# A two-layer graph kernel on one core: the input comes in a second time, features first, and is normalised in that layout; every engine's order is written anew

## The chip, the core and the metric

The kernel runs on one core of a Trainium2 chip. A core has five engines that work through queues of their own and wait for each other by semaphores: TensorE (PE in the profile; PEld is its weight loads), VectorE (DVE), ScalarE (ACT), GpSimd (POOL) and SyncE (SP), which here issues all transfers between HBM and the on-chip memory. TensorE writes to PSUM, of which there are eight banks. The metric is the device time of one execution in microseconds; the times shown are the median of three runs.

## The reference

32 graphs of 256 nodes with 256 features go through two layers. The adjacency is the same for all of them.

```python
def _layernorm(x, axis=-1, eps=1e-05):
    m = jnp.mean(x, axis=axis, keepdims=True)
    v = jnp.var(x, axis=axis, keepdims=True)
    return (x - m) / jnp.sqrt(v + eps)

# x: (32, 256, 256) float32, adj: (256, 256) int32
def _L0_gnn_ref(h, adj, Wq, bq, Wk, bk, Wv, bv, Wo, bo): 
    q = split_heads(h @ Wq.T + bq)
    k = split_heads(h @ Wk.T + bk)
    v = split_heads(h @ Wv.T + bv)
    scores = jnp.einsum('bhqd,bhkd->bhqk', q, k) * scale
    scores = jnp.where((adj == 0)[None, None, :, :], -jnp.inf, scores)
    attn = jax.nn.softmax(scores, axis=-1)
    out = jnp.einsum('bhqk,bhkd->bhqd', attn, v)
    out = out.transpose(0, 2, 1, 3).reshape(b, n, D_MODEL)
    return out @ Wo.T + bo

def _L1_gnn_ref(x, adj, W, b):
    Wi, Wj = (W[:, :Din], W[:, Din:])
    mi = jnp.einsum('bkd,od->bko', x, Wi)
    mj = jnp.einsum('bkd,od->bko', x, Wj)
    deg = adj.astype(x.dtype).sum(axis=1)
    return deg[None, :, None] * (mi + b) + jnp.einsum('ij,bjo->bio', a, mj)

h = jnp.maximum(_layernorm(x, axis=-1), 0.0)
x = x + _L0_gnn_ref(h, adj, ...)
h = jnp.maximum(_layernorm(x, axis=-1), 0.0)
x = x + _L1_gnn_ref(h, adj, ...)
```

## The kernel before

One graph is the unit of work: its 256 nodes are two tiles of 128 partitions (TT = 2), its 256 features two tiles as well (FC = 2). Products in 32-bit precision are split: an operand is kept as a rounded high part and a rest (`..._hi` on ScalarE, `..._lo` on VectorE), and a product is three passes over high and low parts.

A graph goes through these tasks. SP loads X (`load_x`); VectorE takes mean and variance of each node (`statistics_1`: two bn_stats, two bn_aggr, and the addition of epsilon); GpSimd takes the power -0.5 (`rsqrt_1`) and normalises node by node (`norm_1`, result XN). TensorE turns XN to features first (`turn_input`, four transposes), ScalarE and VectorE apply the relu and split the result into HT (`input_hi`, `input_lo`). TensorE then projects (`project_q`, `project_k`, `project_v`), multiplies scores of four heads at a time (`scores` c = 0 and c = 1), VectorE adds the mask and takes row minima (`row_minima` of head 0 to 7, one custom instruction for each node tile), ScalarE takes exponentials (`exps`), TensorE turns the probabilities two heads at a time (`turn_probs` u = 0 to 3), ScalarE copies them out of PSUM (`copy_probs`), TensorE weighs (`weigh`) and turns the reciprocal denominators (`turn_denominators`), VectorE multiplies (`normalise`). `project_out` multiplies by Wo, `add_input` adds the residual XB, which SP loads a second time (`load_residual`). The second layer repeats the normalisation (`statistics_2`, `rsqrt_2`, `norm_2`, `turn_hidden`, `hidden_hi`, `hidden_lo`), multiplies (`neighbours` with w_j, `own` with w_i, `aggregate` with the adjacency), adds (`add_own`, `add_aggregate`) and SP stores OUT.

The work is a software pipeline. Each engine has a function `step(at)` that lists its tasks in the order in which it runs them; `at(k)` is the graph that lies k steps ahead of (or, below zero, behind) the step's own number. So in one step an engine works on up to five graphs. Steps run from -3 to 35; 20 of them, from 8 to 27, are a hardware loop over pairs, the others are written out. Tiles of one graph exist twice (buffers 0 and 1), the probabilities and exponentials once. PSUM banks are shared by tasks by a fixed list, and `bank_read` makes TensorE wait until the last reader of a bank is done. SP, like the others, works in order: a transfer whose wait isn't met holds back those behind it.

Before TensorE's first task 24 products of zeros run. The initial loads (two inputs, the weights, the adjacency, the bias rows) stand ahead of SP's first step.

## Time and profile before

| | |
|---|---|
| median of three runs | 604.23 us (603.69 to 604.68) |
| the profiled execution: time | 603.57 us |
| its span on the core | 601.3 us, granted clock 0.985 on average |
| TensorE busy | 576.9 us, 96% of the span |
| ScalarE, VectorE, GpSimd busy | 510.1, 497.9 and 328.4 us |
| transfers | 28.33 MB, 47 GB/s over the span |

The time of an execution is a little longer than the span, in which the first and the last instruction lie. Busy time counts the instructions of an engine without its waits. TensorE's matmuls are pipelined and their ends are modelled, so a group can seem to overlap the next; the start of a group to the start of the next is the better measure. A line such as L570 can be that of a helper that several tasks use; the tile names tell them apart.

### The profile page before, as it was taken

To read this page: it belongs to the slowest core of one execution; us is meant where nothing else is said; L and a number is where in the kernel's file an instruction comes from. 1 tells how busy PE (TensorE), PEld (TensorE's weight loads), DVE (VectorE), ACT (ScalarE), POOL (GpSimd) and SP (SyncE) were. 2 spreads that over 40 slices of the span, in tenths; PEclk is the share of its full clock that TensorE was granted. 3 is DMA by queue.
4 is the path that set the end of the run, shared out by engine and by line. 5 is a ranking of instruction groups with operands and counts; after the bars stand their busy time and mean duration, and the time that the engine had idled before them with its cause. 6 is when DMAs were issued, how large, how long until landed. Compare 5 with 4: busy or idle time off the path is not lost.

```text
span 601.3 us, 22103 instructions
## 1 busy us (share of the span) xinstructions
PE 576.9 (96%) x7600; PEld 504.6 (84%) x7600; DVE 497.9 (83%) x1871; ACT 510.1 (85%) x1447; POOL 328.4 (55%) x293
## 2 busy tenths in 40 slices
PE   7679999999999999999999999999999999999965
PEld 7658899888889988888988888898888889988854
DVE  5878888988888898888889888888988888888841
ACT  2699888998888899888889988889998888899840
POOL 5236655556656555665645566665556666553451
PEclk9899999999999999999999999999999999999996
DMA  7110111111111101111110111111011111100110
GB/s 235 42 37 20 39 54 55 34 40 56 52 38 49 52 27 42 52 52 37 50 52 25 45 52 52 36 52 52 22 47 52 55 38 53 38 19 20 38 37 35
DMA packets 28685, 28.33 MB, mean 47 GB/s; under 512 B 1760, under 2 KB 28512, under 8 KB 28640
## 3 DMA queue, kind: packets, MB, share of 16 engines
q1 hardware_dynamic: 28640, 27.73, 14.9%
q8 instruction: 28, 0.46, 0.3%
q14 instruction: 17, 0.14, 0.1%
HBM read 19.34 MB, written 8.39 MB: 46 GB/s over the span
## 4 chain that ended last, share of the span: by engine, by line
PE 92%; DVE 3%; issue 1%; DMA 1%; ACT 1%; SPq 0%; POOL 0%; POOLq 0%; DVEq 0%
PE banks L570 31%; PE banks L563 16%; PE banks L647 12%; PE banks L660 11%; PE banks L625 10%; PE banks L577 5%; PE banks L705 5%; PE banks L669 3%; DMA adj_both<-in_adjacency 1%; ACT PR L290 1%; DVE K L393 0%; DVE SM L382 0%; DVE bn L399 0%; DVE X L495 0%; POOLq L32 0%
## 5 line engine op out<-in xcount | busy, mean ns | idle before, releaser
L290 ACT ACTIVATE PR<-SM,MN 128x256 f32<-128x256 f32 x512 | 252.9, 504 | 0.0
L382 DVE CUSTOM_DVE_ANT_0 SM<-banks,mask 128x256 f32<-128x256 f32 x512 | 185.7, 419 | 18.5 <-PE banks L625 18.4
L299 ACT ACTIVATE PT<-banks 128x1024 f32<-128x1024 f32 x128 | 124.2, 1026 | 14.9 <-PE banks L647 12.5
L256 POOL TENSOR_TENSOR X1B<-X,deg_bias 128x512 f32<-128x512 f32 x32 | 41.2, 1288 | 127.6 <-DVE X L495 127.6
L290 ACT ACTIVATION_READ_ACCUMULATOR PR<-SM,MN 128x1 f32 x512 | 100.6, 196 | 0.0
L233 POOL TENSOR_TENSOR OT<-OF,OT 128x512 fp32r<-128x512 f32 x32 | 41.3, 1290 | 98.9 <-ACT OT L336 98.9
L246 POOL TENSOR_SCALAR XN<-X,mv,rs 128x256 f32<-128x256 f32 x64 | 82.1, 1287 | 8.1 <-POOL rs L238 8.1
L647 PE MATMUL banks<-idn,PR 64*128 64x64 f32 x2048 | 79.4, 226 | 0.1
L220 POOL TENSOR_SCALAR XN<-X,mv,rs 128x256 f32<-128x256 f32 x64 | 78.7, 1237 | 0.7 <-POOL rs L212 0.7
L647 PEld LDWEIGHTS banks<-idn,PR 64*128 64x128 f32 x2048 | 69.8, 138 | 10.7 <-issue 5.7
L625 PEld LDWEIGHTS banks<-K,Q 32*128 32x128 f32 x1536 | 50.6, 186 | 22.2 <-issue 15.2
L625 PE MATMUL banks<-K,Q 32*128 32x256 f32 x1536 | 63.6, 296 | 4.9 <-issue 3.0
L660 PE MATMUL banks<-PT,V 128*32 128x256 f32 x1024 | 68.3, 385 | 0.0
L563 PEld LDWEIGHTS banks<-HT,w_q 128*128 128x128 f32 x384 | 46.7, 191 | 15.1 <-issue 15.1
L570 PE MATMUL banks<-w_v,HT 128*128 128x256 f32 x384 | 53.5, 287 | 2.4 <-DVE w_v L444 2.4
L563 PE MATMUL banks<-HT,w_q 128*128 128x256 f32 x384 | 53.1, 288 | 2.3 <-DVE HT L388 2.3
L570 PE MATMUL banks<-w_j,GT 128*128 128x256 f32 x384 | 52.2, 286 | 1.6 <-DVE GT L388 1.4
L399 DVE BATCH_NORM_STATS2 bn<-X 128x6 f32<-128x256 f32 x128 | 48.0, 417 | 5.6 <-DMA X<-in_x 4.5
L570 PE MATMUL banks<-w_o,OT 128*128 128x256 f32 x384 | 50.6, 281 | 1.4 <-issue 1.4
L570 PE MATMUL banks<-w_i,GT 128*128 128x256 f32 x384 | 51.9, 285 | 0.0
L330 ACT ACTIVATE RS<-banks 128x512 f32<-128x512 f32 x32 | 19.1, 598 | 38.4 <-PE banks L669 38.4
L570 PEld LDWEIGHTS banks<-w_j,GT 128*128 128x128 f32 x384 | 48.7, 192 | 2.9 <-DVE GT L388 2.2
(64 smaller groups left out, 1012.7 us busy)
## 6 DMA issues: line engine op xcount, KB each, us to landing
X<-in_x SPq DMA_DIRECT2D x32, 256.0 KB, 2.7
XB<-in_x SPq DMA_DIRECT2D x32, 256.0 KB, 2.9
out<-OUT SPq DMA_DIRECT2D x32, 256.0 KB, 2.1
other_raw<-in_other_weights SPq DMA_DIRECT2D x1, 1024.0 KB, 7.5
qk_raw<-in_qk_weights SPq DMA_DIRECT2D x1, 512.0 KB, 3.9
adj_both<-in_adjacency SPq DMA_DIRECT2D x1, 512.0 KB, 6.3
rows<-in_bias_rows SPq DMA_DIRECT2D x1, 384.0 KB, 9.1
idn<-in_ident SPq DMA_DIRECT2D x1, 64.0 KB, 3.8
```

The source lines that it names most:

```text
L220: last = pool.tensor_scalar(XN[p][:, t], X[p][:, t], mv1[p][:, t, 0:1], rs1[p][:, t:t + 1], ALU.subtract, ALU.mult)
L233: pool.tensor_tensor(OT[p][:, 1], OF[p][:], OT[p][:, 0].bitcast(F32), ALU.subtract).then_inc(ot_ok, 1)
L246: last = pool.tensor_scalar(XN2[p][:, t], X1[p][:, t], mv2[p][:, t, 0:1], rs2[p][:, t:t + 1], ALU.subtract, ALU.mult)
L290: last = act.activation(PR[:, h, t], SM[:, h, t], ACT.Exp, scale=-1.0, bias=MN[p][:, h, t:t + 1], accum_out=DEN[p][:, h, t:t + 1])
L299: act.activation(PT[:, 2 * u:2 * u + 2].rearrange("p h k (t g i) -> p g (h k t) i", t=TT, g=2), T_ps[u].rearrange("p g h (m i) -> p g (h m ...
L382: last = dve.tensor_tensor_reduce(out=SM[:, h, t], in0=S_ps[h][:, t], in1=mask[:, t], scale=1.0, scalar=3e38, op0=ALU.add, op1=ALU.min, ac ...
L399: last = dve.bn_stats(bn[p][:, t], src[p][:, t])
L563: last = pe.matmul(dst[:, c], w[:, u, k, P * c:P * c + P], src[:, v, k], start=(n == 0), stop=(n == FC * len(PASSES) - 1))
L570: last = pe.matmul(dst[:, t], src[:, u, k, P * t:P * t + P], w[:, v, k], start=(n == 0), stop=(n == FC * len(PASSES) - 1))
L625: last = pe.matmul(S_ps[HC * c + a][:, t], Q[p][rows_a, u, c, P * t:P * t + P], K[p][rows_a, v, c], start=(i == 0), stop=(i == len(PASSES) ...
L647: last = pe.transpose(T_ps[u][:, g, h % 2, at_col:at_col + P // 2], PR[rows_g, h, t, P * k:P * k + P], idn[rows_g, rows_g])
L660: last = pe.matmul(O_ps[HD * a:HD * a + HD, c], V[p][:, k, HD * h:HD * h + HD], PT[:, h, k], start=(k == 0), stop=(k == TT - 1))
```

## The change

The host hands the input over a second time, turned (`x_turned`, features first). SP loads it (`load_turned`, tile XT). The statistics still come from X with nodes on partitions; GpSimd now adds epsilon and takes the power into mv1 itself, and SP writes the means and the reciprocal deviations of a graph to HBM (`store_statistics`, two stores of 128x2 numbers) and reads them back spread over all partitions (`spread_statistics`, tile ROWS, 128x512). GpSimd subtracts and multiplies in the turned layout (`centre_1`, `scale_1`, tile XNT), and `input_hi` and `input_lo` read XNT in place of a PSUM bank. TensorE's `turn_input` is gone; `turn_denominators` stays. The addition of epsilon leaves VectorE in both layers. PT is laid out as the turns leave it in PSUM, and `weigh` reads it in runs of 64. Two semaphores are raised once for a group of matmuls in place of once a matmul. The order of every engine is new, and so are the banks and their waits.

```diff
@@ SP: load_x, and its step
-                wait(sp, xn1_ok, n - 1)
+                wait(sp, dve_bn1, n - 1)
                 sp.dma_start(X[p][:], x_t[n]).then_inc(x_loaded[p], N_DMA)
+            def load_turned(n, half, p, early=False):
...
+                wait(sp, xc1_ok, n - 1)
+                stand_alone(sp, sp_passed)
+                sp.dma_start(XT[p][:], xT_t[n]).then_inc(xt_loaded[p], N_DMA)
+
+            def store_statistics(n, half, p):
+                sp.wait_ge(rs1_ok, n + 1)
+                stand_alone(sp, sp_passed)
+
+                wait(sp, rows_spread[p], N_DMA * half)
+                for s in range(2):
+                    sp.dma_start(x_rows[p][s].rearrange("(t q) -> q t", q=P), mv1[p][:, :, s],
+                                 allow_slow_non_contiguous=True).then_inc(rows_stored[p], N_DMA)
+
+            def spread_statistics(n, half, p):
+                sp.wait_ge(rows_stored[p], 2 * N_DMA * (half + 1))
+                stand_alone(sp, sp_passed)
+
+                wait(sp, xn1_ok, n - 1)
+                sp.dma_start(ROWS[p][:], x_rows[p].rearrange("(a s) q -> a s q", a=1).to_broadcast([P, 2, N])
+                             ).then_inc(rows_spread[p], N_DMA)
...
             def step(at):
+                run(store_statistics, at(+1))
+                run(load_turned, at(+1))
+                run(load_residual, at(-1))
+                run(spread_statistics, at(+1))
                 run(store, at(-4))
-                run(load_residual, at(-2))
                 run(load_x, at(+3))
@@ GpSimd
             def rsqrt_1(n, half, p):
                 pool.wait_ge(st1_ok, n + 1)
-                pool.tensor_tensor(rs1[p][:], ve1[p][:], minus_half[:], ALU.pow).then_inc(rs1_ok, 1)
...
+                pool.tensor_scalar(ve1[p][:], mv1[p][:, :, 1], LN_EPS, None, ALU.add).then_inc(ve1_ok, 1)
+                pool.wait_ge(ve1_ok, n + 1)
+                pool.tensor_tensor(mv1[p][:, :, 1], ve1[p][:], minus_half[:], ALU.pow).then_inc(rs1_ok, 1)
+
+            def centre_1(n, half, p):
+                pool.wait_ge(rows_spread[p], N_DMA * (half + 1))
+                pool.wait_ge(xt_loaded[p], N_DMA * (half + 1))
+
+                wait(pool, ht_ok, n - 1)
+                pool.tensor_tensor(XNT[p][:], XT[p][:], ROWS[p][:, 0:1].to_broadcast([P, FC, N]), ALU.subtract
+                                   ).then_inc(xc1_ok, 1)
+
+            def scale_1(n, half, p):
+                pool.wait_ge(xc1_ok, n + 1)
+                pool.tensor_tensor(XNT[p][:], XNT[p][:], ROWS[p][:, 1:2].to_broadcast([P, FC, N]), ALU.mult
+                                   ).then_inc(xn1_ok, 1)
...
             def step(at):
-                run(rsqrt_2, at(-4))
                 run(norm_2, at(-4))
-                run(rsqrt_1, at(+0))
-                run(add_out_bias, at(-3))
-                run(norm_1, at(+0))
+                run(rsqrt_1, at(+1))
+                run(centre_1, at(+0))
+                run(add_deg_bias, at(-4))
+                run(scale_1, at(+0))
+                run(add_out_bias, at(-2))
                 run(attended_lo, at(-3))
-                run(add_deg_bias, at(-3))
+                run(rsqrt_2, at(-3))
@@ VectorE
             def step(at):
+                run(row_minima, at(-2), 3)
                 run(denominators, at(-3))
-                run(k_lo, at(-2))
-                run(copy_v, at(-2))
-                run(row_minima, at(-2), 0)
-                run(row_minima, at(-2), 1)
-                run(row_minima, at(-2), 2)
-                run(input_lo, at(-1))
-                run(row_minima, at(-2), 3)
+                run(statistics_1, at(+2))
                 run(hidden_lo, at(-4))
+                run(normalise, at(-3))
                 run(row_minima, at(-2), 4)
-                run(normalise, at(-3))
+                run(k_lo, at(-1))
                 run(row_minima, at(-2), 5)
                 run(row_minima, at(-2), 6)
                 run(row_minima, at(-2), 7)
-                run(statistics_1, at(+1))
                 run(neighbours_lo, at(-4))
                 run(q_lo, at(-1))
+                run(copy_v, at(-1))
+                run(add_input, at(-3))
+                run(input_lo, at(+0))
+                run(statistics_2, at(-3))
+                run(row_minima, at(-1), 0)
+                run(row_minima, at(-1), 1)
                 run(add_own, at(-4))
-                run(add_input, at(-3))
-                run(statistics_2, at(-3))
+                run(row_minima, at(-1), 2)
                 run(add_aggregate, at(-4))
@@ TensorE
-            def turn_input(n, half, p):
...
             def step(at):
+                run(turn_probs, at(-3), 1)
                 run(turn_probs, at(-3), 2)
-                run(project_v, at(-2))
-                run(scores, at(-2), 0)
+                run(turn_probs, at(-3), 3)
+                run(turn_hidden, at(-4))
                 run(turn_denominators, at(-3))
-                run(turn_probs, at(-3), 3)
-                run(turn_input, at(-1))
-                run(turn_hidden, at(-4))
                 run(weigh, at(-3), 0)
+                run(weigh, at(-3), 1)
                 run(scores, at(-2), 1)
-                run(weigh, at(-3), 1)
+                run(neighbours, at(-4))
                 run(project_q, at(-1))
-                run(neighbours, at(-4))
+                run(project_v, at(-1))
+                run(project_out, at(-3))
+                run(turn_probs, at(-2), 0)
+                run(scores, at(-1), 0)
                 run(own, at(-4))
-                run(project_out, at(-3))
-                run(project_k, at(-1))
                 run(aggregate, at(-4))
-                run(turn_probs, at(-2), 0)
-                run(turn_probs, at(-2), 1)
+                run(project_k, at(+0))
```

SP's queue just ahead of the hardware loop, before the change: the residual stands behind the store of OUT, and X behind that, with a wait for the normalised input of the graph two ahead of it in the same buffer.

```order
L193 DMA out<-OUT_0 128x2x256 [waits out_ok]
L189 DMA XB_0<-in_x 128x2x256 [waits x1_ok]
L173 DMA X_1<-in_x 128x2x256 [waits xn1_ok]
L193 DMA out<-OUT_1 128x2x256 [waits out_ok]
L189 DMA XB_1<-in_x 128x2x256 [waits x1_ok]
```

The same place after the change; x_rows is the statistics' place in HBM.

```order
L195 DMA x_rows_0<-mv1_0 128x2x1 [waits rs1_ok,rows_spread_0]
L195 DMA x_rows_0<-mv1_0 128x2x1
L187 DMA XT_0<-in_x_turned 128x2x256 [waits xc1_ok]
L222 DMA XB_0<-in_x 128x2x256 [waits x1_ok]
L203 DMA ROWS_0<-x_rows_0 128x512 [waits rows_stored_0,xn1_ok]
L226 DMA out<-OUT_1 128x2x256 [waits out_ok]
L179 DMA X_0<-in_x 128x2x256 [waits dve_bn1]
```

X has stayed the last issue of a step, but the store of OUT is now directly ahead of it, and the residual has moved ahead of the store.

VectorE a step before the loop, before the change, from the last row minima (ISA rows with SM) over the statistics of X to add_own (MIB): this X is the graph two steps ahead of the one whose scores these are.

```order
L382 ISA SM,MN_1<-banks,mask 128x256
L382 ISA MN_1 128x1
L399 BN_STATS bn1_0<-X_0 128x6 [waits xn1_ok,x_loaded_0]
L399 BN_STATS bn1_0<-X_0 128x6
L406 BN_AGGR mv1_0<-bn1_0 128x2 [waits dve_bn1]
L406 BN_AGGR mv1_0<-bn1_0 128x2
L409 TENSOR_SCALAR ve1_0<-mv1_0 128x2 [waits dve_mv1]
L507 TENSOR_TENSOR MJ_1<-banks,MJ_1 128x512 [waits mjhi_ok]
L393 SCALAR_TENSOR_TENSOR Q_0<-banks,bq_s,Q_0 128x256 [waits qhi_ok]
L393 SCALAR_TENSOR_TENSOR Q_0<-banks,bq_s,Q_0 128x256
L513 SCALAR_TENSOR_TENSOR MIB_1<-banks,deg,X1B_1 128x256 [waits x1b_ok,mi_mm]
L513 SCALAR_TENSOR_TENSOR MIB_1<-banks,deg,X1B_1 128x256
```

After the change, from the last operation of a step (OUT) over the third task of the next, which is the statistics of X.

```order
L565 TENSOR_TENSOR OUT_0<-banks,MIB_0 128x512 [waits stored_0,a_mm,mib_ok]
L427 ISA SM,MN_1<-banks,mask 128x256 [waits s_mm,exp_ok]
L427 ISA MN_1 128x1
L427 ISA SM,MN_1<-banks,mask 128x256
L427 ISA MN_1 128x1
L517 RECIPROCAL RD_0<-DEN_0 128x16 [waits exp_ok]
L522 COPY RDX_0<-RD_0 128x256 [waits r_mm,dve_rd]
L522 COPY RDX_0<-RD_0 128x256
L444 BN_STATS bn1_1<-X_1 128x6 [waits x_loaded_1]
L444 BN_STATS bn1_1<-X_1 128x6
L451 BN_AGGR mv1_1<-bn1_1 128x2 [waits dve_bn1,rows_stored_1]
L451 BN_AGGR mv1_1<-bn1_1 128x2
```

The statistics of X stood behind all row minima of a step, two thirds through it; now they stand behind one row minimum and the denominators at its beginning.

## Rows read from the trace of the kernel before

**Rows 1.** the page: busy us and share of the span; engines on the chain that ended last.

```profile
PE 576.9 (96%) x7600; PEld 504.6 (84%) x7600; DVE 497.9 (83%) x1871; ACT 510.1 (85%) x1447; POOL 328.4 (55%) x293
...
PE 92%; DVE 3%; issue 1%; DMA 1%; ACT 1%; SPq 0%; POOL 0%; POOLq 0%; DVEq 0%
```

**Rows 2.** two stretches: busy us of PE, PEld, DVE, ACT, POOL; clock; DMA share; GB/s.

```profile
200.00:250.00 50.00, 50.00 (x689) 43.42 (x687) 43.35 (x164) 44.79 (x128) 29.83 (x27) 1.00 0.13 42
...
5.00:10.00 5.00, 4.82 (x36) 4.58 (x34) 3.38 (x11) 1.30 (x3) 4.52 (x4) 1.00 1.04 349
```

**Rows 3.** TensorE's timeline: start us, us, group [idle before].

```profile
144.65 1.63 PE L563 MATMUL banks<-HT,w_q 128*128 128x256 f32 x12
...
304.19 1.58 PE L570 MATMUL banks<-w_j,GT 128*128 128x256 f32 x12
305.61 1.59 PE L570 MATMUL banks<-w_i,GT 128*128 128x256 f32 x12
...
460.59 1.63 PE L563 MATMUL banks<-HT,w_q 128*128 128x256 f32 x12
...
547.93 1.63 PE L563 MATMUL banks<-HT,w_q 128*128 128x256 f32 x12
```

**Rows 4.** groups by line: busy us, mean ns of one, idle before and releaser.

```profile
L577 PE MATMUL banks<-idn,XN 128*128 128x128 f32 x256 | 36.0, 282 | 4.7 <-POOL XN L246 4.7
...
L228 POOL TENSOR_TENSOR XB<-XB,rows 128x512 f32<-128x512 f32 x32 | 40.8, 1275 | 2.9 <-DMA XB<-in_x 2.3
```

**Rows 5.** VectorE's timeline inside one steady step, columns as in rows 3.

```profile
319.83 0.41 DVE L382 CUSTOM_DVE_ANT_0 SM<-banks,mask 128x256 f32<-128x256 f32 x1
...
320.52 0.68 DVE L487 TENSOR_TENSOR OF<-banks,RS 128x512 f32<-128x512 f32 x1
...
323.18 0.75 DVE L399 BATCH_NORM_STATS2 bn<-X 128x6 f32<-128x256 f32 x2
324.07 0.25 DVE L406 BATCH_NORM_AGGREGATE mv<-bn 128x2 f32<-128x6 f32 x2
324.36 0.17 DVE L409 TENSOR_SCALAR ve<-mv 128x2 f32<-128x2 f32 x1
324.44 0.68 DVE L507 TENSOR_TENSOR MJ<-banks,MJ 128x512 fp32r<-128x512 f32 x1
325.04 0.87 DVE L393 SCALAR_TENSOR_TENSOR Q<-banks,bq_s,Q 128x256 fp32r<-128x256 f32 x2
325.82 0.87 DVE L513 SCALAR_TENSOR_TENSOR MIB<-banks,deg,X1B 128x256 f32<-128x256 f32 x2
...
328.62 0.69 DVE L522 TENSOR_TENSOR OUT<-banks,MIB 128x512 f32<-128x512 f32 x1
```

**Rows 6.** DMA issues: KB each, median us from issue to landing.

```profile
X<-in_x SPq DMA_DIRECT2D x32, 256.0 KB, 2.7
XB<-in_x SPq DMA_DIRECT2D x32, 256.0 KB, 2.9
...
rows<-in_bias_rows SPq DMA_DIRECT2D x1, 384.0 KB, 9.1
...
bias_cols<-in_biases SPq DMA_DIRECT2D x1, 2.0 KB, 4.1
```

**Rows 7.** SP's timeline: when it issued transfers in the steady part.

```profile
301.71 0.37 SPq L173 DMA_DIRECT2D X<-in_x  x1
...
329.47 0.40 SPq L193 DMA_DIRECT2D out<-OUT  x1
330.06 0.37 SPq L189 DMA_DIRECT2D XB<-in_x  x1
```

**Rows 8.** TensorE's timeline at the start: first projection, first and fourth graph's scores.

```profile
12.16 1.65 PE L563 MATMUL banks<-HT,w_q 128*128 128x256 f32 x12 [2.33 <-DVE HT L388]
...
20.41 0.98 PE L625 MATMUL banks<-K,Q 32*128 32x256 f32 x24
...
68.60 0.98 PE L625 MATMUL banks<-K,Q 32*128 32x256 f32 x24
```

More of the change, by code:

```diff
@@ L69, in graph_layers @@
         ve1 = two("ve1", [P, TT])
-        rs1 = two("rs1", [P, TT])
-        XN = two("XN", [P, TT, D])
+        XT = two("XT", [P, FC, N])
+        ROWS = two("ROWS", [P, 2, N])
+        XNT = two("XNT", [P, FC, N])
         HT = two("HT", [P, 2, FC, N], F32R)
@@ L121, in graph_layers @@
         stored = [sem(f"stored_{i}") for i in range(2)]
+        xt_loaded = [sem(f"xt_loaded_{i}") for i in range(2)]
+        rows_stored = [sem(f"rows_stored_{i}") for i in range(2)]
+        rows_spread = [sem(f"rows_spread_{i}") for i in range(2)]
         SETUP_DVE = 7
@@ L284, in exps @@
                 act.wait_ge(min_ok, H * n + h + 1)
-                wait(act, t_mm, H * (n - 1) + 2 * (h // 2) + 2)
+                wait(act, t_mm, H // 2 * (n - 1) + h // 2 + 1)
                 if h == 0:
@@ L414, in statistics_1 @@
                 dve.wait_ge(x_loaded[p], N_DMA * (half + 1))
-                wait(dve, xn1_ok, n - 1)
-                statistics(n, p, X, bn1, mv1, ve1, dve_bn1, dve_mv1, st1_ok)
+                statistics(n, p, X, bn1, mv1, dve_bn1, st1_ok,
+                           free=lambda: wait(dve, rows_stored[p], 2 * N_DMA * half))
             dve.memset(zeros[:], 0.0).then_inc(zeros_set, 1)
```

147 lines of the change are left out of this document (71 added, 76 removed).

## The prediction

> **What bounds the kernel now.** Read the busy shares first: TensorE is busy 576.9 us of a span of 601.3, and the chain that ended last lies on it for 92% [rows 1]. The share alone does not say what a stage is worth, so read a stretch in the middle next: from 200 to 250 us TensorE is busy in all 50.00, ScalarE in 44.79, VectorE in 43.35, at full clock [rows 2]. TensorE bounds every full step, with ScalarE about 10% and VectorE about 13% behind. Then take the period: the product with w_q of one graph starts at 144.65 and that of the graph 18 steps later at 460.59, so a step is 315.94/18 = 17.55 us inside the hardware loop [rows 3]. A step saved by 0.1 us is worth some 2.8 us, because about 28 of the steps are full.
>
> **What leaves TensorE.** The 4 turns of the input are gone. The line that makes them and the turns of the second layer together costs 36.0 us for 256 matmul instructions [rows 4]; half of that is 18.0 us, 0.56 us a step; busy ends are modelled and reach into the next group (the product with w_j is busy 1.58 but its follower starts after 1.42 [rows 3]), so I take 0.51. A step bounded by TensorE alone would be 17.55 - 0.51 = 17.04 us. The rest of TensorE's work is the same in number: the denominators are still turned, and the weighing reads its probabilities in runs of 64 in place of 256. The trace shows no read in such runs; nothing below it, a few tenths of the weighing above; I take nothing. Fewer semaphore increments leave, and I take nothing for them either.
>
> **What is added, and what hides it.** Centring and scaling on GpSimd are two 128x512 operations in place of two 128x256 ones; the 128x512 addition with a spread row takes 1275 ns [rows 4], so they cost about what they replace. GpSimd is busy 29.83 of 50 us [rows 2]; it takes over the addition of epsilon (from nearly nothing up to a microsecond each, twice a step), and its idle time covers that. The two stores of 128x2 numbers, the broadcast read and the extra input load stand on SP's queue; the stores have about 10 us before the queue next comes to a step that needs them, since in between it waits for the next first residual sum. The nearest row for small pieces is bias_cols, 4.1 us to landing, for a broadcast read rows, 9.1 us behind a megabyte [rows 6]. In the steady steps both are hidden at the first figure. VectorE loses the two additions of epsilon.
>
> By the Trainium skill ("DMA: Bandwidth & Descriptors", Rules for kernel authors) a transfer whose last dimension isn't contiguous is lowered to one descriptor per element. No row here shows a transfer of single numbers; by the page each of the two stores would be 256 descriptors, and it names no price for one. The 10 us of cover and the sum do not use it.
>
> **A new loop through SP.** This is what the profile of before lets one work out. Before, X for a graph is issued at 301.71 [rows 7], 21.5 us ahead of the statistics that read such a tile at 323.18 [rows 5]: its landing of 2.7 us [rows 6] is covered. Now VectorE's statistics for graph g+3 stand third in step g+1, and SP issues that X as its last act of step g, behind the store of the output, which waits for the last VectorE operation of step g. Between the two VectorE has only one row minimum and the denominators (some 1.5 us) to do. So VectorE waits for a transfer in every step, and the way from one statistics to the next is a closed loop:
>
> Start to start on VectorE [rows 5]: the two bn_stats to the two bn_aggr 324.07 - 323.18 = 0.89, the aggregates about 0.17 (the small operation at 324.36 lets its follower start 0.08 later, two of them 0.16), so 1.06. Each 128x512 operation 0.60 (324.44 to 325.04). A row minimum of one head 0.69 (319.83 to 320.52). A pair of 128x256 operations 0.78 (325.04 to 325.82). From the statistics to the last operation there now stand: statistics of the input and of X1, 2 x 1.06 = 2.12; hidden_lo, normalise, neighbours_lo, copy_v, add_input, input_lo, 6 x 0.60 = 3.60; row minima 4, 5, 6, 7, 0, 1, 2, 7 x 0.69 = 4.83; k_lo, q_lo, add_own, 3 x 0.78 = 2.34. Sum 12.89. Then add_aggregate to the issue of the store, 329.47 - 328.62 = 0.85; store to the next issue, 330.06 - 329.47 = 0.59 [rows 5, 7]; landing behind a store, 2.9 (XB stood there) [rows 6]. Together 12.89 + 0.85 + 0.59 + 2.9 = 17.23, I take 17.2: it is longer than TensorE's 17.04 and shorter than 17.55. With X's 2.7 it would be 17.0, with 3.4 it would be 17.7: those are the ends.
>
> Is VectorE held up inside this loop by others? hidden_lo releases the product with w_j, and w_q, w_v, w_o follow on TensorE; at 1.42 each (305.61 - 304.19) [rows 3] and 1.6 for the last one's end, 0.7 + 4.3 + 1.6 = 6.6 us pass until add_input may start. On VectorE the same stretch is 0.60 + 0.60 + 4 x 0.69 + 0.78 + 0.60 + 0.78 + 0.60 = 6.7. So it isn't, by a tenth. TensorE then waits some 0.2 us ahead of w_j in each step. The saving is 0.35 a step in place of 0.51: of the 28 periods from the fourth graph's scores on, 23 at 17.2 and 5, where no X is awaited yet or any more, at 17.0 make 480.6 us. Before, 20 looped ones at 17.55 and 8 written out at (547.93 - 460.59)/5 = 17.47 [rows 3] make 490.8. **-10.2 us.**
>
> **The start.** Before, the first projection begins at 12.16 and the first scores at 20.41 [rows 8]. Now the first statistics must go to HBM and back, and their stores queue behind all initial loads: rows is issued about 4.3 and lands 9.1 later [rows 6], at 13.4; two more inputs of 256 KB at 349 GB/s [rows 2] add 1.5, so 14.9; the stores land near 16, the broadcast near 19 (2.9 as XB). Centre and scale 2 x 1.28, the two HT operations 0.6 each, hand-overs 0.4: the projection starts at about 23.3, 11 late. The first scores, with TensorE's clock low again after the wait and the other weights' split behind q, come at about 33, 12.6 late. Then part is regained: between the first and fourth graph's scores stand 48.2 us before (68.60 - 20.41) [rows 8], but the first step now has only half of the scores and little else to do on ScalarE, which then needs 44.79/50 x 17.5 = 15.7 us a step [rows 2]. I lay out 8.7 + 15.8 + 16.4 = 41. **+5.5 us**; the ends are +2 (no queueing, some of it regained) and +12.6 (nothing regained).
>
> **The end.** The second half of the last graph's scores moves a step later, behind turns and weighings of the graph before, while ScalarE's exponentials bound that stretch either way. Between 0 and +5; I take about two products of 1.42 [rows 3], **+2.5 us**.
>
> **Sum.** -10.2 + 5.5 + 2.5 = -2.2. The profiled execution took 603.57, so 601.4; the median of the three runs shown, 604.23, is 0.66 above it: 602.0 us. Under 0.2% (1.2 us) a measurement of this kernel hardly tells a change from none.
>
> **Rivals.**
> 1. *The load is hidden anyway* (X lands in 2.7 or less, or other holes let the store go earlier): TensorE is the bound again at 17.04, 23 x 0.2 = 4 to 5 us better than my sum, 597.5. For it speaks X's own median of 2.7, when no store runs ahead of it; against it, that XB behind a store took 2.9.
> 2. *The start isn't regained* (slower). Place: the first three steps. If ScalarE and SP's round trips (store, broadcast, next store, each waiting for the last) keep the first steps as long as before, the 12.6 us remain: 7.1 more than my sum, 609. It decides from about 9 us of lag at the fourth graph's scores. For it: every first operation sits behind a megabyte of loads; against: two graphs' statistics can be under way.
> 3. *The loop is longer*: X behind the store lands in 3.4, or VectorE and TensorE, tied within a tenth, lose another 0.3 to each other. 23 x 0.4 = 9 us worse: 611.
> 4. *The statistics' round trip is itself the bound*: the stores need over 10 us, or the broadcast over 6 (its reader on GpSimd comes that much later). At the 9.1 of rows the reader would be 3 us late, of which perhaps half is slack: 23 x 1.5 = 35, 637. But rows waited for the megabyte ahead of it.
>
> **How the numbers follow.** My forecast 0.40 (its own range 599 to 606), rival 1 0.24, rival 2 0.18, rival 3 0.13, rival 4 0.05. The predicted time is 602.0. Leaving out rival 4 and the ends of 1 and 3, the range is 594 to 611. Faster by over 0.2%, below 603.0: all but a tenth of rival 1 and 0.28 of mine, 0.49. Within 0.2%: 0.09 of mine and 0.08 from small lags in rivals 1 to 3, 0.17. Slower: 0.34.
>
> **What would show it.** Right: VectorE idle about 2 us before bn_stats of X in each full step, released by the X load; the period 17.2, with TensorE idle a little ahead of w_j and busy below 96%; the first w_k product near 23 us. The turns of XN gone from the first half of L577's count. Wrong: TensorE without holes and a period of 17.0 (rival 1); first scores to fourth scores near 48 us (rival 2); GpSimd idle for ROWS (rival 4). My layout of the first steps, worked out from single durations, is the weakest part.

## The result: 10% slower, and the profile after

The changed kernel takes 669.87 us (median of 4 runs, 660.83 to 670.20) against 604.45 us of the kernel before on the same chip (603.69 to 605.21): a ratio of 1.104, with a 95% interval of 1.099 to 1.109. The prediction was 602.0 us with a range of 594 to 611, so the result lies far outside it. The profiled execution took 669.65 us. Medians here are of all runs of a kernel, ratios mainly of its fast ones (not over 1.5% above its fastest), so the two can differ a little.

The page of the changed kernel first, the lines that answer to [rows 1] and [rows 6]; the DMA lines count packets, MB and the share of 16 engines' span that the packets took.

```profile
span 667.9 us, 22219 instructions
...
PE 579.7 (87%) x7472; PEld 508.8 (76%) x7472; DVE 492.4 (74%) x1807; ACT 510.3 (76%) x1447; POOL 340.7 (51%) x357
...
DMA packets 59406, 45.19 MB, mean 68 GB/s; under 512 B 20192, under 2 KB 55136, under 8 KB 59360
...
PE 38%; DVE 18%; DMA 15%; issue 11%; ACT 11%; SPq 3%; another core or an unknown queue 2%; POOL 1%; DVEq 1%; ACTq 0%; POOLq 0%
...
X<-in_x SPq DMA_DIRECT2D x32, 256.0 KB, 2.9
XT<-in_x_turned SPq DMA_DIRECT2D x32, 256.0 KB
ROWS<-x_rows SPq DMA_DIRECT2D x32, 256.0 KB, 3.5
```

TensorE's busy time has hardly grown, 576.9 to 579.7 us, with 128 matmuls fewer, but its share of the chain fell from 92% to 38%. DMA and "issue", 1% of the chain each before, are now 15% and 11%: time in which the chain waits for a transfer, or for nothing that the profile shows.

Next, where the 66.6 us of span come from. The prediction cut the span at the first scores of the fourth and of the last graph, so the same cut is made here; before, the fourth graph's stand at 68.60 [rows 8] and the last graph's, in the same timeline, at 559.32:

```profile
559.32 0.98 PE L625 MATMUL banks<-K,Q 32*128 32x256 f32 x24
```

TensorE's timeline of the changed kernel, the first scores of the first, the fourth and the last graph:

```profile
42.22 1.65 PE L663 MATMUL banks<-K,Q 32*128 32x256 f32 x24
...
85.64 0.98 PE L663 MATMUL banks<-K,Q 32*128 32x256 f32 x24
...
621.18 0.98 PE L663 MATMUL banks<-K,Q 32*128 32x256 f32 x24
```

Up to the fourth graph 85.64 - 68.60 = 17.0 us are lost; between there and the last graph (621.18 - 85.64) - (559.32 - 68.60) = 44.8; from there to the end (667.9 - 621.18) - (601.3 - 559.32) = 4.7. The prediction had 5.5, -10.2 and 2.5.

**The middle.** Most steps come near the predicted 17.2 us, some don't. The chain of the changed kernel in order of time (start us, us, what), through an ordinary step and a long one:

```profile
260.26 2.80 DMA X<-in_x
...
264.96 1.65 PE banks L613 x12
...
277.75 6.79 DMA X<-in_x
...
286.45 2.93 PE banks L613 x12
```

In the ordinary step the load of X takes 2.80 us on the chain and the product with w_j follows 4.7 us after its issue. In the next step the load of the same 256 KB takes 6.79 us; w_j comes 8.7 us after the issue and then itself takes 2.93 us in place of 1.65, because TensorE's granted clock fell to 0.50 while it waited (1.2 GHz, from 286.5 to 289.2 us; 1.00 in the ordinary step).

In TensorE's timeline five steps are of 22.0 to 26.8 us, 31 us above five steps of 17.5; eleven more, of 18.1 to 20.8, make another 15 (three of 18.4 to 18.6 are left even in number 4 below). The undisturbed ones last 17.4 to 17.5 us. The waits of the changed kernel (us in all, times, longest) show X's lateness, and a second kind of wait in the last two rows:

```profile
DVE bn L444 <- DMA X<-in_x: 97.7, 30, 11.8
...
PE banks L613 <- DVE GT L433: 29.4, 19, 7.0
...
ACT MJ L393 <- remote: 6.8, 4, 3.2
...
ACT Q L358 <- remote: 5.0, 4, 2.6
```

"Remote" is a releaser that no record of this core names. The kernel before has no such row. What SyncE issues around the late X, from its timeline:

```profile
277.75 0.38 SPq L179 DMA_DIRECT2D X<-in_x  x1
278.58 0.87 SPq L195 DMA_DIRECT2D x_rows<-mv  x2
279.71 0.38 SPq L187 DMA_DIRECT2D XT<-in_x_turned  x1
```

The two stores of statistics, 512 pieces of four bytes (the packets under 512 B on the page went from 1760 to 20192), are issued 0.83 us behind X, into the same queue, and the turned input 1.1 us behind them. Where this trace has the landing records of a later step complete, the stores land 7.3 to 9.1 us after their issue and the turned input 8.2 to 11.1; the residual, of the same size, takes 2.5 to 2.9 in the loop.

**The start.** The chain there consists of transfers:

```profile
7.95 11.16 DMA x_rows<-mv
...
20.55 8.25 DMA x_rows<-mv
...
30.24 9.38 DMA x_rows<-mv
...
40.08 8.21 DMA X<-in_x
```

Each of the first three graphs' statistics takes 8 to 11 us to land. The second time no initial load is left ahead of it in the queue, only the broadcast and X, 256 KB each, issued in the last 1.4 us. So such a store takes about 8 us or more also without a long queue ahead of it.

### The profile page after: what moved, and what is told of

Read it like the earlier page. It is cut to its first block, busy times and chain, and to the rows that moved or that the text cites. A ratio compares the mean times of both kernels' runs of the same rounds, so it can differ in the third digit from the quotient of the medians.

```text
span 667.9 us, 22219 instructions
## 1 busy us (share of the span) xinstructions
PE 579.7 (87%) x7472; PEld 508.8 (76%) x7472; DVE 492.4 (74%) x1807; ACT 510.3 (76%) x1447; POOL 340.7 (51%) x357
## 2 busy tenths in 40 slices
DMA packets 59406, 45.19 MB, mean 68 GB/s; under 512 B 20192, under 2 KB 55136, under 8 KB 59360
## 4 chain that ended last, share of the span: by engine, by line
PE 38%; DVE 18%; DMA 15%; issue 11%; ACT 11%; SPq 3%; another core or an unknown queue 2%; POOL 1%; DVEq 1%; ACTq 0%; POOLq 0%
PE banks L613 18%; DMA X<-in_x 11%; PE banks L606 8%; ACT PR L336 5%; DMA x_rows<-mv 4%; DVE SM L427 4%; PE banks L663 3%; PE banks L684 3%; PE banks L741 2%; DVE bn L444 2%; DVE MIB L556 2%; PE banks L696 2%; ACT PT L345 2%; DVE OUT L565 2%
## 5 line engine op out<-in xcount | busy, mean ns | idle before, releaser
L444 DVE BATCH_NORM_STATS2 bn<-X 128x6 f32<-128x256 f32 x128 | 47.9, 416 | 97.8 <-DMA X<-in_x 97.7
L281 POOL TENSOR_SCALAR ve<-mv 128x2 f32<-128x2 f32 x32 | 7.1, 223 | 192.5 <-DVE mv L451 192.5
L336 ACT ACTIVATION_READ_ACCUMULATOR PR<-SM,MN 128x1 f32 x512 | 105.1, 205 | 0.0
L613 PE MATMUL banks<-w_j,GT 128*128 128x256 f32 x384 | 60.5, 313 | 32.6 <-DVE GT L433 29.4
L613 PEld LDWEIGHTS banks<-w_j,GT 128*128 128x128 f32 x384 | 53.6, 214 | 39.1 <-DVE GT L433 35.0
L291 POOL TENSOR_SCALAR XN<-X,mv,rs 128x256 f32<-128x256 f32 x64 | 78.7, 1234 | 8.7 <-POOL rs L283 8.7
L606 PE MATMUL banks<-HT,w_k 128*128 128x256 f32 x384 | 54.3, 294 | 19.1 <-DVE HT L433 19.0
L606 PEld LDWEIGHTS banks<-HT,w_k 128*128 128x128 f32 x384 | 50.7, 199 | 19.9 <-issue 19.0
L696 PE MATMUL banks<-PT,V 128*32 128x256 f32 x1024 | 63.0, 383 | 0.0
L613 PE MATMUL banks<-w_v,HT 128*128 128x256 f32 x384 | 52.7, 288 | 8.7 <-DVE w_v L487 7.3
L258 POOL TENSOR_TENSOR XNT<-XT,ROWS 128x512 f32<-128x512 f32 x32 | 41.7, 1304 | 31.1 <-DMA ROWS<-x_rows 31.1
L613 PEld LDWEIGHTS banks<-w_v,HT 128*128 128x128 f32 x384 | 49.6, 195 | 9.1 <-DVE w_v L487 7.5
```

The source lines that it names most:

```text
L258: pool.tensor_tensor(XNT[p][:], XT[p][:], ROWS[p][:, 0:1].to_broadcast([P, FC, N]), ALU.subtract).then_inc(xc1_ok, 1)
L291: last = pool.tensor_scalar(XN2[p][:, t], X1[p][:, t], mv2[p][:, t, 0:1], rs2[p][:, t:t + 1], ALU.subtract, ALU.mult)
L336: last = act.activation(PR[:, h, t], SM[:, h, t], ACT.Exp, scale=-1.0, bias=MN[p][:, h, t:t + 1], accum_out=DEN[p][:, h, t:t + 1])
L444: last = dve.bn_stats(bn[p][:, t], src[p][:, t])
L606: last = pe.matmul(dst[:, c], w[:, u, k, P * c:P * c + P], src[:, v, k], start=(n == 0), stop=(n == FC * len(PASSES) - 1))
L613: last = pe.matmul(dst[:, t], src[:, u, k, P * t:P * t + P], w[:, v, k], start=(n == 0), stop=(n == FC * len(PASSES) - 1))
```

## Experiments

Theory A, from this: the stores in pieces of four bytes hold up the DMA engines for 8 to 10 us, and what else is under way at that time comes late. Its rivals: the loop through SyncE or the doubled traffic makes X late (B); the round trip through HBM is long whatever is stored (C). All runs stand beside the kernel before on the same chip (604.6 to 605.4 us).

**1. The stores left out.**

```
 def store_statistics(n, half, p):
     sp.wait_ge(rs1_ok, n + 1)
...
+    if not is_early(n):
+        return
     for s in range(2):
...
```

The waits that counted the later stores ask for the first ones only.

> Leaves out the two stores of the row statistics for every graph after the second; the broadcast then reads the statistics of the first two graphs, everything else runs as in the changed kernel. Theory A (the 512 stores of four bytes hold up the DMA engines for 8 to 10 us, and in some steps X, issued 0.8 to 1.0 us ahead of them, completes only with them; the loop through SyncE has no slack, so TensorE waits and its clock falls): no X later than about 3.5 us after its issue, no steady step above 18 us, 669.9 less the 31 us of the five late steps and most of the 16 us of the other long ones: about 622 to 640. Rival B (the loop itself, with the doubled traffic of XT and the broadcast, makes X late; the element stores are innocent): the late steps stay, 660 to 670. Rival C (the round trip through HBM is long, whatever is stored): the start keeps its 23 us and the steps go down to 17.4, about 640.

Measured: 626.84 us (ratio 1.034, 1.031 to 1.037), 43 us less. After the first graphs every step is between 17.0 and 18.4 us, most 17.4 to 17.6. The late steps are gone, as theory A said, and the time is in its range, with X, turned input, broadcast and their order unchanged: B falls. The steps are not shorter than 17.4.

**2. X ahead of the store of the output.**

```
+    run(load_x, at(+3))
     run(store, at(-4))
-    run(load_x, at(+3))
```

> Same computation; in SyncE's step the load of X for the graph after next but one stands ahead of the store of out, directly behind the broadcast of the statistics, and no longer behind add_aggregate. Theory A: X is issued about 10 us after the element stores and clear of them, so it lands in about 3 us and no loop runs through SyncE: late steps gone, steady steps at TensorE's own 17.0 to 17.2 rather than 17.4, about 620 to 635. Rival B (the doubled traffic makes X late wherever it is issued): X's landing still spreads to 6 or 9 us, hidden now because it has 6 us of slack: 625 to 640 with late landings still to be seen. Rival C (other long steps have another cause, the denominators or the statistics' own arrival): only the 31 us of the five steps with a late X go or less, some of them come back as waits for the turned input: 640 to 670.

Measured: 672.49 us (1.106, 1.098 to 1.114): nothing gained, a miss for what all theories expected. X now has several us of slack, and the shortest steps are 16.94 us, but others last 19 to 23. DMA is only 4% of this chain; "another core or an unknown queue" is 6% and "issue" 13%, and the waits on remote releasers have grown from 12.3 us in the changed kernel to 52.7 (six rows, of which ACT Q has 19.6 and ACT MJ 13.2). One such place in the timeline of this kernel:

```profile
185.00 1.23 PE L606 MATMUL banks<-HT,w_q 128*128 128x256 f32 x9
187.44 0.59 PEld L606 LDWEIGHTS banks<-HT,w_q 128*128 128x128 f32 x3 [1.42 <-issue]
187.46 0.78 PE L606 MATMUL banks<-HT,w_q 128*128 128x256 f32 x3 [1.24 <-issue]
```

The product stops after nine of its twelve matmuls, and nothing in the program makes a matmul inside the twelve wait. ScalarE and VectorE stand still at the same time, until releasers that have no record. The DMA view of the stretch from 176 to 192 us has one packet of instructions:

```profile
q8 instruction: 1, 0.02, 3.3%
```

3.3% of 16 engines' 16 us is 8.4 us for this one packet of 16 KB. So theory A gets a wider form, still to be tested: the pieces hold up whatever the DMA engines carry, perhaps the engines' own next instructions too, not only X.

**3. Pieces of 16 bytes**, as the numbers lie in a partition, one store in place of two:

```
-for s in range(2):
-    sp.dma_start(x_rows[p][s].rearrange("(t q) -> q t", q=P), mv1[p][:, :, s], ...)
+sp.dma_start(x_rows[p], mv1[p][:].rearrange("q t s -> q (t s)")).then_inc(rows_stored[p], N_DMA)
...
```

The broadcast, and GpSimd's reading of it, follow the new layout.

> Same computation; the statistics of a graph go to HBM in one store of 128 pieces of 16 bytes, as they lie in a partition, in place of two stores of 256 pieces of four bytes; GpSimd reads the broadcast rows with a stride of 16 bytes. SyncE's order is as in the changed kernel. Theory A: a quarter of the packets, so the store's landing falls from 10 to about 3 or 4 us, each of the start's three round trips is some 6 us shorter (about 15 to 18 us in all), and X is no longer caught: 600 to 620. Rival B: the late steps stay, 640 to 660, only the start is shorter. Rival C (8 to 11 us is what a store followed by a broadcast takes, whatever the pieces): start and steps as now, 660 to 670. If GpSimd's strided reads are slower than its plain ones, centring and scaling show it in their mean.

Measured: 624.30 us (1.032, 1.028 to 1.037), 45.6 us less than the changed kernel and just above the 600 to 620 of theory A. No step after the first graphs is longer than 18.6 us. GpSimd's centring rose from 1304 to 1594 ns with the stride, off the path. The stores land after 2.4 to 4.3 us in the steps, the turned input after 3.8 to 5.4. C falls: the first scores now come at 34.05, 8.2 us earlier. The steps stay at 17.5.

**4. Both.**

> The stores of 16 bytes and the earlier load of X together; same computation. Theory A with the loop: neither late X nor a loop through SyncE, steady steps at TensorE's 17.0 to 17.2 against 17.55 of the kernel before, a start 5 to 10 us later than before: 595 to 608. If the two edits cure the same thing, this is within a few us of the better of them; if the loop's lack of slack costs something of its own (0.3 us a step), some 8 to 10 us below the kernel with stores of 16 bytes alone.

Measured: 606.10 us (1.002, 1.000 to 1.003), 18.2 us less than number 3, where 8 to 10 were expected of X's place. TensorE's products with w_q of two successive graphs, and a stretch of 200 us (busy us of PE, PEld, DVE, ACT, POOL; clock; DMA share; GB/s):

```profile
210.44 1.59 PE L611 MATMUL banks<-HT,w_q 128*128 128x256 f32 x12
...
227.39 1.59 PE L611 MATMUL banks<-HT,w_q 128*128 128x256 f32 x12
...
200.00:400.00 200.00, 200.00 (x2733) 176.08 (x2732) 175.73 (x666) 184.17 (x530) 134.41 (x132) 1.00 0.26 79
```

The step is 16.95 us and TensorE busy in all of it. Like the kernel before, numbers 1, 3 and 4 have no wait on a remote releaser. The same stretch with the pieces of 16 bytes and X behind the store, and what TensorE waits for there ahead of w_j:

```profile
200.00:400.00 200.00, 192.17 (x2622) 168.93 (x2622) 166.51 (x634) 178.10 (x513) 124.77 (x124) 1.00 0.27 75
...
247.65 1.65 PE L618 MATMUL banks<-w_j,GT 128*128 128x256 f32 x12 [0.43 <-DVE GT L438]
```

So the loop through SyncE is there: with X behind the store of the output a step takes about 0.5 us more.

**5 and 6. The pieces put back, unread.** Number 4, and behind each store of 16 bytes the changed kernel's stores of single numbers as well, both or one of them:

```
 sp.dma_start(x_rows[p], mv1[p][:].rearrange("q t s -> q (t s)")).then_inc(rows_stored[p], N_DMA)
+for s in range(2):      # one of the two: range(1)
+    sp.dma_start(unread[p][s].rearrange("(t q) -> q t", q=P), mv1[p][:, :, s], ...)
```

> The kernel with stores of 16 bytes and the earlier X (606.1 us), and behind each store of 16 bytes the changed kernel's two stores of 256 pieces of four bytes as well, into a tensor in HBM that nothing reads; of all waits only VectorE's two steps later, before it overwrites the statistics, asks for them. Theory A in its wider form (the pieces themselves hold up whatever else the DMA engines carry, the engines' next instructions too: in the kernel with X loaded early TensorE paused in the middle of the twelve matmuls of one projection, which wait for nothing, and ScalarE and VectorE stood until an unrecorded releaser): the pauses come back though nothing waits for the pieces, steady steps at 17.7 to 22 us again, 645 to 675. Rival (the loss came from waiting for the pieces: the broadcast behind them, the statistics that arrive late): steady steps stay at 16.95, 606 to 610.

> As the kernel with 512 unread pieces, but only the first of the two stores: 256 unread pieces of four bytes for each graph. Theory A: the pieces have half the time on the engines, 4 to 5 us after their issue in place of 8 to 10, so fewer transfers and instruction loads are caught: between 606 and the time with 512, at half the way or less, 610 to 640. If a threshold decides (nothing is caught as long as the pieces are gone before the next load): 606 to 610. Rival (waiting for the pieces was the loss): 606 to 610 as well, but then with 512 too.

Measured: 733.43 us with 512 pieces (718.59 to 736.89, too far apart for a ratio), 708.41 us with 256 (1.169, 1.163 to 1.174). That the pieces do harm by themselves holds, and more strongly than expected: pieces that nothing waits for in the trace cost some 100 us with 256 and 112 to 131 with 512, where the same pieces, awaited, cost 66 between numbers 4 and 2. The waits on remote releasers come to 114.1 us (512 pieces) and 100.0 (256) in the profiled executions, of 735.54 and 717.91 us. In number 2 the broadcast is issued only once the pieces have landed; here it and the turned input run among them. That this makes the difference is argued, not shown. Half of the pieces do far more than half of the harm, against what was expected.

**7. The pieces alone, in the kernel before.** Behind the load of X in each step:

```
+for s in range(2):
+    sp.dma_start(unread[p][s].rearrange("(t q) -> q t", q=P), idn[:, s:s + 4:2], ...)
```

> The kernel before, and in each of SyncE's steps, behind the load of X, two stores of 256 pieces of four bytes (columns of the identity) into a tensor in HBM that nothing reads; only SyncE, two steps later, waits for them. Before, X and XB were issued one to two steps ahead of their use, so a load that is some us late costs nothing there, and there is no round trip. Theory A in its wider form (the pieces hold up the engines' next instructions too): engines pause with nothing to wait for, the chain has time under an unknown queue and under issue, 625 to 670. Rival (the pieces cost only where a step waits for data that comes late): 604 to 608.

**8. The same, with a load of 256 KB behind them:**

```
+sp.dma_start(XE[p][:], x_t[n]).then_inc(xe_loaded[p], N_DMA)
```

> The kernel before with its 512 unread pieces in each step (614.3 us) and directly behind them a load of 256 KB that nothing reads, as the turned input stands behind the pieces in the changed kernel; only SyncE, two steps later, waits for it. If the pieces do most of their harm when whole transfers queue behind them (so that what else goes over the DMA engines, instructions too, waits for both): 625 to 660, with more steps above 18 us. If the harm of the pieces is their own and the changed kernel's greater loss comes from its waits for data alone: 612 to 618.

Measured: 614.32 us (1.010, 1.004 to 1.016), between the two expectations, and 640.35 us (1.058, 1.049 to 1.067). The page's line of instruction packets of the kernel before, of number 7 and of number 8:

```profile
q8 instruction: 28, 0.46, 0.3%
```

```profile
q8 instruction: 28, 0.46, 0.6%
```

```profile
q8 instruction: 28, 0.46, 0.7%
...
POOL XB L247 <- DMA XB<-in_x: 47.9, 29, 8.2
```

By these rounded shares the same 28 packets take 0.3% x 16 x 601.3 / 28 = 1.0 us each before, 2.1 with the pieces, 2.5 with pieces and load; by the records of the single packets 1.2, 2.0 and 2.7. Both have waits on remote releasers again, 7.5 and 16.0 us in all. In number 8 GpSimd also waits 47.9 us for the residual load, for which it waited 2.3 us in all before. The pieces alone cost 2 to 10 us by the interval of the ratio; with a transfer queued behind them that nobody reads, about 35. So here they are dear with a transfer behind them. The load without the pieces was not run in this kernel; numbers 1 and 3 carry the turned input and the broadcast and have no step above 18.6 us behind the start. That in the changed kernel it is the turned input that makes the pieces dear is argued, not shown.

**9. X out of the pieces' way.** The changed kernel; SyncE issues a graph's stores only when the X issued ahead of them has landed:

```
 def step(at):
+    run(await_x, at(+2))      # sp.wait_ge(x_loaded[p], N_DMA * (half + 1))
     run(store_statistics, at(+1))
```

> The changed kernel, with one wait added on SyncE: before it issues a graph's two stores of statistics it waits until the X that it issued just ahead of them has landed, so the pieces can't be in X's way; everything else, the pieces too, is as there. Theory A, narrow (the late X is what costs): the five steps with a late X are gone and with them about 31 us, 635 to 645; the statistics start some 2 us later, which their slack takes. Theory A, wide (the pieces hold up other things as much: the turned input, the broadcast, the engines' next instructions): X is never late, but other long steps remain or come, as in the kernel that loaded X early with all its pieces (672): 650 to 680.

Measured: 698.34 us (690.39 to 707.17; 1.156, 1.146 to 1.165); the narrow form falls, and the 650 to 680 of the wide one was still too low. X's slowest load landed in 5.9 us (9.3 in the changed kernel), but the pieces go out later, and the waits of this kernel have a new entry beside X's:

```profile
DVE bn L448 <- DMA X<-in_x: 82.6, 28, 12.4
POOL XNT L262 <- DMA ROWS<-x_rows: 54.7, 14, 12.6
```

The broadcast, waited for 4 times in the changed kernel (31.1 us, all in the start), is now waited for 14 times. The stores had a cover of about 10 us and used most of it; moved back by X's landing, their round trip is itself on the path. It isn't the whole loss: the waits on remote releasers are 55.9 us here, 12.3 in the changed kernel.

**10 and 11. The start, and the end.** Number 10 is number 4 with the first graph's store ahead of the adjacency and its broadcast ahead of the other weights; number 11 adds two small instructions on GpSimd in the steps where no statistics are due:

```
+store_statistics(0, 0, 0, early=True)
 sp.dma_start(adj_both[:], ...)
+spread_statistics(0, 0, 0, early=True)
 sp.dma_start(other_raw[:], ...)
```

```
 run(rsqrt_1, at(+1))
+if at(+1) is None and at(-4) is not None:
+    rsqrt_of_nothing()        # a scalar multiply and a power on 128x2 constants
```

> The kernel with stores of 16 bytes and the earlier X (606.1 us); in SyncE's start the first graph's store of statistics is issued before the adjacency, the other weights and the bias rows, and its broadcast before the other weights, in place of behind them all. The start's chain there had SyncE's issues to 7.92 us, the store's 6.31 us behind 1.5 MB of other loads and the broadcast's 3.67 us. Issued at about 6 us and landing in about 3, the first projection comes 4 to 6 us earlier: 600 to 602.5. If the other weights, now later, hold up the first graph's w_v: no gain, 605 to 607.

> As the kernel with the earlier first store, and in the steps in which no further graph's statistics are due GpSimd computes two small instructions on constants in the place of that graph's reciprocal root (about 0.95 us). In those steps VectorE's two copies of the reciprocal denominators took 2.2 to 2.45 us against 0.50 in the steady steps, each ending as an instruction of GpSimd ended, and TensorE waited 1.6 us for them. Theory D (a copy of VectorE's and an instruction of GpSimd's on whole tiles don't run at the same time, and the small instructions leave a gap for the copies): two to three steps are 1.4 us shorter, 597 to 600, 2 to 4 us under the kernel with the earlier store alone. Rival (the copies are late for another reason): the same as that kernel, or up to 2 us more, since GpSimd does more.

Measured: 604.81 us (1.000, 0.998 to 1.002) and 599.19 us (0.990, 0.987 to 0.993). In number 10 the earlier store landed in 3.0 us, as expected, but the second graph's store, now behind the megabyte of other weights, took 7.5, and only 1.3 us came out, less than the 4 to 6 expected. Number 11 gained 5.6 us more, where 2 to 4 were expected. VectorE's copies of the reciprocals beside GpSimd, in number 4, in a steady step and in one of the last:

```profile
509.65 0.77 POOL L249 TENSOR_TENSOR mv<-ve,minus_half 128x2 f32<-128x2 f32 x1
509.88 0.50 DVE L527 COPY RDX<-RD 128x256 f32<-128x256 f32 x2
...
526.29 1.56 POOL L263 TENSOR_TENSOR XNT<-XT,ROWS 128x512 f32<-128x512 f32 x1
526.84 2.44 DVE L527 COPY RDX<-RD 128x256 f32<-128x256 f32 x2
527.80 1.33 POOL L306 TENSOR_TENSOR X1B<-X,deg_bias 128x512 f32<-128x512 f32 x1
```

and in number 11, in the same step:

```profile
524.67 0.72 POOL L296 TENSOR_TENSOR unread_rsqrt<-half,minus_half 128x2 f32<-128x2 f32 x1
524.78 0.49 DVE L544 COPY RDX<-RD 128x256 f32<-128x256 f32 x2
525.36 1.57 POOL L272 TENSOR_TENSOR XNT<-XT,ROWS 128x512 f32<-128x512 f32 x1
```

A pair of copies that ran beside a small operation took 0.50 us, beside GpSimd's whole tiles 2.44, ending as these ended; with the small instructions put in front it is 0.49 again. By the Trainium skill ("SBUF — State Buffer", SBUF: two separate sides) VectorE and GpSimd share a pair of ports under an exclusive lock, and a 32-bit copy inside SBUF is a VectorE operation that takes it; the trace agrees for whole tiles, and for the power on 128x2 numbers it shows no wait. The profiled executions of numbers 10 and 11 have spans of 604.3 and 597.2 us. Of these 7.1 us the last two steps give 3.2 (18.59 and 18.33 to 16.81 and 16.94 us), the part behind the last graph's first scores 3.9, and 20 steps in the middle 1.5 (16.88 each in place of 16.95, though the edit leaves them as they are: why is open); the start is 1.9 longer.

**12. Both first graphs' statistics in front**, otherwise number 11 (the store and broadcast of graph 1 also ahead of the other weights).

> As the kernel with the earlier first store and GpSimd's small instructions at the end (599.2 us), but with the stores and broadcasts of the statistics of both first graphs ahead of the other weights and the bias rows. There the first graph's store landed in 3.0 to 3.4 us and the second's, behind the other weights, in 7.5 to 7.7 us. With both in front, the second graph's turned input is ready about 5 us earlier, and the other weights are issued about 6 us later and land at about 24 us, about when the first graph's values want them: 594 to 598. If they come too late: 599 to 602.

Measured: 600.73 us (0.991, 0.988 to 0.994), no better than number 11: the first w_q now starts at 27.75 in place of 25.17. Number 11 is the fastest kernel of this study, 1.0% under the kernel before.

## Why the prediction was wrong, step by step

The three parts of the span by the prediction's own cut, as differences to the kernel before in us, from TensorE's first scores as above (the fourth and the last graph's in numbers 3, 4 and 11, whose spans are 619.5, 604.1 and 597.2):

```profile
77.19 0.98 PE L668 MATMUL banks<-K,Q 32*128 32x256 f32 x24
572.85 0.98 PE L668 MATMUL banks<-K,Q 32*128 32x256 f32 x24
```

```profile
78.11 0.98 PE L668 MATMUL banks<-K,Q 32*128 32x256 f32 x24
557.55 0.98 PE L668 MATMUL banks<-K,Q 32*128 32x256 f32 x24
```

```profile
78.21 0.98 PE L685 MATMUL banks<-K,Q 32*128 32x256 f32 x24
552.41 0.98 PE L685 MATMUL banks<-K,Q 32*128 32x256 f32 x24
```

```
                        start   middle    end     sum
predicted                +5.5    -10.2   +2.5    -2.2
changed kernel          +17.0    +44.8   +4.7   +66.6
3, pieces of 16 bytes    +8.6     +4.9   +4.7   +18.2
4, and X earlier         +9.5    -11.3   +4.6    +2.8
11, and a gap for copies +9.6    -16.5   +2.8    -4.1
```

**What leaves TensorE** was right: 16.95 us a step in number 4 against the 17.04 worked out, from 17.55. The longer reads in runs of 64 cost nothing that shows.

**The new loop through SP** was right in kind and too short. VectorE idles about 2.1 us ahead of X in each ordinary step, and TensorE 0.4 us ahead of w_j; but the ordinary step is 17.4 to 17.5, not 17.2, and in number 3, which has the loop without the pieces of four bytes, some steps last 18.0 to 18.3. Its middle is +4.9, 15 us above the forecast (some 3 of these are the late copies that number 11 takes away). So the prediction would have been too low without these pieces as well: the 624.30 of number 3 lies above its range. Number 4 against number 3 shows the loop's worth: 16.2 us in the middle. Rival 3, which made the step 17.6 and the time 611, describes the ordinary steps best.

**"In the steady steps both are hidden at the first figure"** is the step that failed. It asked only whether the stores land within their cover of 10 us, by the row of bias_cols, 4.1 us. That row is of another form: the kernel before loads bias_cols in 128 packets of 16 bytes, as number 3 stores, and not in pieces of four. Those need 7.3 to 9.1 us in the steps and up to 11.2 in the start, and mostly they do land in time: GpSimd waits for the broadcast only in the start. What the step left out is that 512 pieces do not only take time themselves but take it from everything else: X (five steps, 31 us), and the stops on remote releasers. The sum had nothing for that; it is most of the 55 us between the middle's +44.8 and -10.2. Rival 4 priced long stores at 637 us and gave that 0.05; its mechanism, the reader on GpSimd waiting, isn't what happened in the steady steps. It came only in number 9.

The sentence on the Trainium skill ("DMA: Bandwidth & Descriptors", Rules for kernel authors) had the count right: 20192 - 1760 = 18432 small packets more, of which 32 x 512 = 16384 are the pieces. The sum did not use it. On the same page (Specifications) 512 bytes is the least transfer at full rate, and below it the engine reads, changes and writes back; no run here shows that mechanism, and the pieces of 16 bytes, below it too, do no such harm.

**The start.** The layout had the first stores land near 16 us, some 1 us behind the loads ahead of them. In number 4 they land at 14.4 (8.04 + 6.31), and its first marks hold: w_k at 22.82 (23.3 predicted) and the first scores at 33.39 (33). With pieces of four bytes they land at 19.1, the marks are 26.96 and 42.22, and the stores that follow hold SyncE up in turn, so that VectorE stands 11.8 and then 7.6 us for the next two X. That is 9.2 of the 11.5 us by which the start was too low. The rest is the regaining: from first to fourth scores it is 43.4 us in the changed kernel and 44.7 in number 4 (41 predicted, 48.2 before). With 9.5 us at the fourth scores number 4 just passes the 9 from which rival 2 was to decide.

**The end** was mis-sized by 2 us, for a reason that it did not name: a copy that waits for GpSimd. Without such waits, in number 11, it is +2.8, near the +2.5 predicted. In number 4 two other late pairs lie ahead of the last graph's first scores, so that its -11.3 holds 3.2 us of loss; that it comes near the predicted -10.2 is partly luck.

Shown: that the pieces cause the long steps and the remote waits (taken out in numbers 1 and 3, put in in 5 to 7), and that X's place costs 0.5 us a step (3 and 4). Only argued: that the stops inside a product are engines that wait for instructions. For it speaks the packet of 8.4 us beside such a stop and that the longest packet takes 7.3 us in the changed kernel, 1.6 before and 2.6 in number 4, which has no such stop. Against it: the packet in number 2 runs from 181.98 to 190.30, and the engines go on at 187.46 to 188.10, ahead of its end; and from 187 to 539 us of the changed kernel no instruction packet is recorded, while six of its nine remote waits lie there.

Why pieces of four bytes hold up the queues and 128 pieces of 16 bytes don't stays open; size and number of the pieces weren't varied apart. It isn't the time of the packets: each takes 9 ns in the traces (median), of four bytes or of 16. Nor do they leave late, as the changed kernel's packets from 279 to 281 us show, behind the stores issued at 278.58:

```profile
DMA packets 823, 0.27 MB, mean 136 GB/s; under 512 B 560, under 2 KB 823, under 8 KB 823
```

Nearly all of the 512 pieces are among these 560, yet the stores land only at 286.5. Where the time goes between, no view shows.

## What to carry to other kernels

Count the packets of a store before its bytes: here 2 KB in 512 pieces took about three times as long to land as 256 KB in whole rows, and most of the cost fell on other transfers and engines, so a check that the store itself has time enough misses it. Lay small results out so that a partition's numbers leave in one piece, and let the reader take the stride. A load that is issued behind the last result of a step closes a loop through the queue; look for a place where its buffer has long been free.

## What the runs showed that was not expected

- Pieces that nothing waits for cost 100 us and more (708.41 and 733.43 against 606.10), with whole transfers behind them; alone, in a kernel whose loads have slack, 2 to 10 us.
- A product of twelve matmuls stops in the middle, for 1.2 us in number 2 and 1.9 in number 8, only in kernels with pieces of four bytes in their steps; one packet of instructions took 8.4 us in place of 1.2.
- A pair of VectorE copies of 128x256 numbers takes 0.50 us or 2.44, by what GpSimd does at that time; 0.95 us of needless small work on GpSimd made two steps 1.4 and 1.8 us shorter.
